# A Mixture-of-Experts Tail: Residual Added in DRAM for Ten Tiles, on VectorE for Six, in Chunks of 2, 4, 4, 4, 2

## The chip, the cores and the metric

The kernel runs on one core of a Trainium2 chip. The metric is the device time of one execution in microseconds (us). A core has five engines that work beside one another: TensorE (PE, matrix products), VectorE (DVE), ScalarE (ACT), GpSimd (POOL) and SyncE (SP, which here only issues DMAs). They share SBUF with 128 partitions, and meet by semaphores. Sixteen DMA engines carry what any of the queues issues.

## What is computed

Tokens are x[4, 512, 256], 2048 rows of 256 in f32. The reference has two residual layers:

```
x = x + tanh(g_xattn) * cross_attention(layernorm(x), ctx)
x = x + tanh(g_ffn)   * moe(layernorm(x))

moe(f):  probs = softmax(f @ gate_W); top 2 of 8 experts, weights made to sum to 1
         out = 0.5 * gelu(f @ shared_W + shared_b)
         out = out + combine[:, e] * (gelu(f @ W1[e] + b1[e]) @ W2[e] + b2[e])   for each e
         mean, var over the 256 columns
         return (out - mean) * rsqrt(var + 1e-5) * gamma + beta
```

The change touches only the last part: the normalisation of the mixture's output, its scale by gamma and tanh(g_ffn), and the sum with x.

## The kernel before

The 2048 tokens are 16 tiles of 128 rows; tile t lies in `X[:, t, :]`, 1 KB per partition. In the attention stage a loop over the tiles updates X in place; its last work on a tile is GpSimd's addition of tanh(g)*beta, counted by the semaphore `x_beta`. So X is complete for all tiles long before the mixture ends.

The shared part of the mixture's output is stored to a DRAM buffer, `acc_rows`, in four stores of four tiles from SP (line 410, semaphores `st_acc`). Behind them SP loads the b2 rows of all experts (line 413, 1 MB). Then the mixture runs over 39 tiles of 128 sorted (token, expert) pairs. For each, GpSimd issues a gather of the rows (`gather`, line 541, two tiles ahead of their use), TensorE transposes and multiplies them, ScalarE and VectorE evaluate GELU, and GpSimd issues a scatter that adds the result to `acc_rows` in DRAM (line 562, semaphores `sc`). All gathers and scatters stand in GpSimd's own order, and each waits for what its slot needs.

When the last scatter has landed, the tail begins. SP issues four loads of `acc_rows` into `F`, four tiles each (line 418). For each chunk k:

- `statistics(k)` on VectorE: four bn_stats (line 1055), four aggregates (line 1058), and the variance with epsilon (line 1060)
- GpSimd raises it to the power -0.5 (line 576)
- `scales(k)` on VectorE: the bias, minus mean times rstd (line 1070)
- ScalarE normalises tile by tile in place (line 759)
- `gain(k)` on VectorE multiplies by tanh(g)*gamma (line 1084)
- `add_residual(k)` on GpSimd adds F to X (line 571), and SP stores X (line 423)

Of the last chunk, two tiles go another way: VectorE centres and scales them (line 1063) and then multiplies by rstd and adds X in one instruction, `finish` (line 1077). VectorE's order is statistics of chunk 0, then for each k: scales(k), statistics(k+1), finish(k), gain(k). GpSimd's order is power 0, power 1, add 0, power 2, add 1, power 3, add 2, add 3. SP waits for the stores at the end.

Of the kernel before, what the change touches and what calls it, by code (L numbers as in the profile page):

```python
# [19 lines left out]
P = 128  # L20
B, S, D = 4, 512, 256
# [6 lines left out]
TILES = TOKENS // P  # L28
TPB = S // P
# [1 line left out]
HC = HID // P  # L31
JC = INNER // P

LAST_BY_DVE = [0, 0, 0, 2]
MTILES = (CHOICES * TOKENS + EXPERTS * (P - 1)) // P
PAIRS = CHOICES * TILES
BANK = 512
# [15 lines left out]
ALU = mybir.AluOpType  # L53
# [4 lines left out]
def build(nc, x, ctx_in, g_xattn, g_ffn, Wq, Wk, Wv, Wo, bo, W1, b1, W2, b2, gate_W, shared_W, shared_b,  # L58
          gamma, beta, out, xn2_dram, acc_dram):
    stack = ExitStack()  # L60
    with stack:
# [3 lines left out]
        def sem(name):  # L65
            return stack.enter_context(nc.semaphore(name))
# [16 lines left out]
        X = sb("X", [P, TILES, D])  # L83
# [135 lines left out]
            sem(n) for n in "xsTl_ready gl_ready yb_ready y_ready gi_ready".split()]  # L219
        eq_ready, pool_oh, etile_ready, xTl_ready = [  # L220
            sem(n) for n in "eq_ready pool_oh etile_ready xTl_ready".split()]
        ld_f = [sem(f"ld_f{k}") for k in range(B)]
        f_last, f_cen, f_norm, f_gam, f_rstd, f_ve, f_pow, f_out, st_out = [
            sem(n) for n in "f_last f_cen f_norm f_gam f_rstd f_ve f_pow f_out st_out".split()]

        dve_waits, pool_waits = sem("dve_waits"), sem("pool_waits")

# [2 lines left out]
        def wait(eng, s, value):  # L230

            if not isinstance(value, int) or value > 0:
                eng.wait_ge(s, value)
# [133 lines left out]
        @block.sync  # L367
        def _(sp):
            def load(q):
                e, v = divmod(q, QUARTERS)  # L370
                low_written(sp, q - 2)
                sp.dma_start(stage_of(q % 2, v), quarter_of(e, v)).then_inc(ldq[q % 2], 16)

            sp.dma_start(ctx_sb[:, :, :], ctx_in.rearrange("b k d -> (b k) d").rearrange("(t p) d -> p t d", p=P)
                         ).then_inc(ld_ctx, 16)
            for k in range(2):
                part = slice(INNER // 2 * k, INNER // 2 * (k + 1))
                sp.dma_start(Wk_sb[:, :, part], Wk[:, part].rearrange("(c p) n -> p c n", p=P)
                             ).then_inc(ld_wk[k], 16)
            sp.dma_start(Wq_sb, Wq.rearrange("(c p) n -> p c n", p=P)).then_inc(ld_wq, 16)  # L380
            for b in range(B):
                sp.dma_start(X[:, TPB * b:TPB * (b + 1), :], x_t[:, TPB * b:TPB * (b + 1), :]).then_inc(ld_x[b], 16)
            load(0)
            load(1)
            sp.dma_start(Wv_sb, Wv.rearrange("(c p) n -> p c n", p=P)).then_inc(ld_wv, 16)
            sp.dma_start(Wo_sb, Wo.rearrange("(j p) n -> p j n", p=P)).then_inc(ld_wo, 16)
            first = QUARTERS * (EARLY + 1)
            for q in range(2, first):
                load(q)


            with sp.Fori(0, B) as b:
                for v in range(QUARTERS):
                    wait(sp, pool_lo, 4 * b + (first + v - 1))
                    sp.dma_start(stage_of(v % 2, v), quarter_of(b + (EARLY + 1), v)).then_inc(ldq[v % 2], 16)
                    i = b * TPB + v
                    wait(sp, xn2_ready, i + 1)
                    sp.dma_start(at(xn2_rows, i), xn2_b[v % 2]).then_inc(st_xn2[v % 2], 16)
                    wait(sp, x2T_ready, i + 1)
                    sp.dma_start(at(XN2T, i), xn2T_b[v % 2][:, :, :].rearrange("p c n -> p (c n)")  # L400
                                 ).then_inc(st_x2T[v % 2], 16)
            for k in range(B):
                if k < 2:
                    q = QUARTERS * EXPERTS - 2 + k
                    low_written(sp, q - 2)
                    sp.dma_start(stage_of(q % 2, q % QUARTERS), quarter_of(EXPERTS - 1, q % QUARTERS)
                                 ).then_inc(ld_last[q % QUARTERS], 16)
                tiles = slice(TPB * k, TPB * (k + 1))
                sp.wait_ge(z_gelu, TPB * (k + 1))
                sp.dma_start(acc_rows[:, tiles, :], XN2T[:, tiles, :]).then_inc(st_acc[k], 16)  # L410
            for k in range(2):
                sp.wait_ge(st_acc[k], 16)
            sp.dma_start(b2_bc, b2.rearrange("e n -> (e n)").partition_broadcast(P)
                         .rearrange("p (e n) -> p e n", e=EXPERTS)).then_inc(ld_b2, 16)
            for s in range(2):
                sp.wait_ge(sc[s], 16 * ((MTILES - s + 1) // 2))
            for k in range(B):
                sp.dma_start(F[:, TPB * k:TPB * (k + 1), :], acc_rows[:, TPB * k:TPB * (k + 1), :]
                             ).then_inc(ld_f[k], 16)
            for k in range(B):  # L420
                sp.wait_ge(f_out, k + 1)
                wait(sp, f_last, sum(LAST_BY_DVE[:k + 1]))
                sp.dma_start(out_t[:, TPB * k:TPB * (k + 1), :], X[:, TPB * k:TPB * (k + 1), :]
                             ).then_inc(st_out, 16)
            sp.wait_ge(st_out, 16 * B)
            sp.wait_ge(pad_acc, 16)

        @block.gpsimd
        def _(pool):
# [135 lines left out]
            mixture_steps(pool, mix)  # L565


            def add_residual(k):
                part = slice(TPB * k, TPB * (k + 1) - LAST_BY_DVE[k])
                pool.wait_ge(f_gam, k + 1)  # L570
                pool.tensor_tensor(X[:, part, :], X[:, part, :], F[:, part, :], ALU.add).then_inc(f_out, 1)

            for k in range(B):
                tiles = slice(TPB * k, TPB * (k + 1))
                pool.wait_ge(f_ve, k + 1)
                pool.tensor_tensor(rstd[:, tiles], nmr[:, tiles], mhalf[:, 0:TPB], ALU.pow).then_inc(f_pow, 1)
                if k >= 1:
                    add_residual(k - 1)
            add_residual(B - 1)

        @block.scalar
        def _(act):
# [170 lines left out]

            mixture_steps(act, mix)

            for k in range(B):
                act.wait_ge(f_rstd, k + 1)
                for t in range(TPB * k, TPB * (k + 1) - LAST_BY_DVE[k]):
                    m = act.activation(F[:, t, :], F[:, t, :], ACT.Identity, bias=nmr[:, t:t + 1],
                                       scale=rstd[:, t:t + 1])  # L760
                m.then_inc(f_norm, 1)

        @block.vector
        def _(dve):
# [280 lines left out]
            mixture_steps(dve, mix)  # L1045


            def own(k):
                return range(TPB * (k + 1) - LAST_BY_DVE[k], TPB * (k + 1))

            def statistics(k):
                tiles = slice(TPB * k, TPB * (k + 1))
                dve.wait_ge(ld_f[k], 16)
                for t in range(TPB * k, TPB * (k + 1)):
                    m = dve.bn_stats(st[:, t, :], F[:, t, :])
                link(m)
                for t in range(TPB * k, TPB * (k + 1)):
                    m = dve.bn_aggr(mv[:, t, :], st[:, t, :])
                link(m)
                dve.tensor_scalar(nmr[:, tiles], mv[:, tiles, 1], LN_EPS * ACC_SCALE ** 2, None, ALU.add  # L1060
                                  ).then_inc(f_ve, 1)
                for t in own(k):
                    dve.scalar_tensor_tensor(F[:, t, :], F[:, t, :], mv[:, t, 0:1], tgam[:, :], ALU.subtract,
                                             ALU.mult).then_inc(f_cen, 1)

            def scales(k):

                tiles = slice(TPB * k, TPB * (k + 1))
                dve.wait_ge(f_pow, k + 1)
                dve.scalar_tensor_tensor(nmr[:, tiles], mv[:, tiles, 0], -1.0, rstd[:, tiles], ALU.mult, ALU.mult  # L1070
                                         ).then_inc(f_rstd, 1)

            def finish(k):
                for t in own(k):
                    dve.wait_ge(f_cen, sum(LAST_BY_DVE[:k + 1]))
                    dve.wait_ge(x_beta, TILES)
                    dve.scalar_tensor_tensor(X[:, t, :], F[:, t, :], rstd[:, t:t + 1], X[:, t, :], ALU.mult,
                                             ALU.add).then_inc(f_last, 1)

            def gain(k):  # L1080
                part = F[:, TPB * k:TPB * (k + 1) - LAST_BY_DVE[k], :]
                n = TPB - LAST_BY_DVE[k]
                dve.wait_ge(f_norm, k + 1)
                dve.tensor_tensor(part, part, tgam[:, :].unsqueeze(1).to_broadcast([P, n, D]), ALU.mult
                                  ).then_inc(f_gam, 1)

            statistics(0)
            for k in range(B):
                scales(k)
                if k + 1 < B:  # L1090
                    statistics(k + 1)
                finish(k)
                gain(k)

        @block.tensor
        def _(pe):
# [279 lines left out]
```

## Time and profile before

| What | Value |
|---|---|
| Median of 3 runs | 538.21 us (536.66 to 538.3) |
| The profiled execution, its own time | 536.22 us |
| Its span, first to last instruction | 534.5 us |
| TensorE busy | 466.5 us (87%) |
| VectorE, ScalarE, GpSimd busy | 333.7, 303.9, 273.4 us |
| Last scatter issued | 497.53 us |
| Tail loads issued | from 501.35 us |
| Last store issued | 527.74 us |

All positions are microseconds from the start of the span. The profiled execution lies 1.7 us above its span, and the median 2.0 us above the profiled execution.

### The profile page before, as it was taken

Reading aid. Unit: us, or ns where it says so; the run is one execution under the profiler, and the core shown is the slowest. Engines: PE = TensorE matmul, PEld = TensorE weight load, DVE = VectorE, ACT = ScalarE, POOL = GpSimd, SP = SyncE. Lnnn points to the kernel's source line nnn. Section 1 sums busy time; section 2 is a strip of 40 time slices with the busy share of each in tenths; the row PEclk is TensorE's granted clock in tenths of the full one; section 3 lists DMA queues with packets and bytes.
Section 4 is the critical chain, followed back from the end, with each engine's and each line's share of the span. In section 5 each row is a group of like instructions: output and inputs, shape, how many; then the busy total and the mean of one; then the engine's idle time right before and its main releaser. Section 6 shows DMA issues by size and latency. Waiting matters only on the chain.

```text
span 534.5 us, 10396 instructions
## 1 busy us (share of the span) xinstructions
PE 466.5 (87%) x2544; PEld 302.6 (57%) x2545; DVE 333.7 (62%) x768; ACT 303.9 (57%) x689; POOL 273.4 (51%) x262
## 2 busy tenths in 40 slices
PE   4898889999999989988999999999999999998000
PEld 4776467777777755545555555555555555554000
DVE  0786757767777449816656666666666666666283
ACT  1698677667677637124545656565656565555040
POOL 4547778778788865512333333333434343342163
PEclk9999989999999995679999999999999999999655
DMA  6944333233233235141222222222222222222423
GB/s 249 370 138 151 104 114 107 83 109 95 91 109 118 89 130 157 39 148 29 43 41 29 41 40 45 39 41 39 39 39 39 39 39 39 39 40 31 132 76 118
DMA packets 35260, 46.23 MB, mean 86 GB/s; under 512 B 3298, under 2 KB 30755, under 8 KB 35107
## 3 DMA queue, kind: packets, MB, share of 16 engines
q1 hardware_dynamic: 26064, 33.82, 19.0%
q0 software_dynamic: 7536, 10.36, 12.0%
q10 hardware_dynamic: 1634, 1.75, 1.1%
q8 instruction: 12, 0.20, 0.1%
q14 instruction: 14, 0.11, 0.1%
HBM read 32.29 MB, written 11.53 MB: 82 GB/s over the span
## 4 chain that ended last, share of the span: by engine, by line
PE 68%; DVE 10%; DMA 7%; ACT 5%; POOL 4%; issue 4%; POOLq 0%; SPq 0%; ACTq 0%; DVEq 0%
PE PS L1332 18%; PE PS L1344 12%; PE PS L1247 9%; PE PS L1322 7%; PE PS L1348 6%; PE PS L1203 4%; DMA AT<-xn_rows,gslot 2%; DMA stage<-L_ffn_W 2%; PE PS L1207 2%; PE PS L1223 2%; PE PS L1301 2%; PE PS L1121 2%; DVE AT L968 2%; POOL WE L294 1%; DMA AT<-acc_rows 1%
## 5 line engine op out<-in xcount | busy, mean ns | idle before, releaser
L737 ACT ACTIVATE AT<-PS,b1T 128x128 f32<-128x128 f32 x312 | 88.6, 366 | 93.9 <-PE PS L1322 93.9
L1332 PE MATMUL PS<-WE,R 128*128 x468 | 108.9, 383 | 0.0
L562 POOL DMA_INDIRECT acc_rows<-AT,sslot x39 | 61.9, 1586 | 88.2 <-DVE AT L1039 88.2
L1011 DVE SCALAR_TENSOR_TENSOR AT<-AT 128x512 f16<-128x512 f32 x78 | 54.0, 692 | 84.4 <-ACT AT L742 84.4
L1344 PE MATMUL PS<-WE,AT 128*128 x312 | 103.7, 379 | 3.2 <-ACT AT L742 1.8
L1348 PE MATMUL PS<-WE,AT 128*128 x312 | 85.1, 273 | 0.4 <-DVE AT L1011 0.2
L541 POOL DMA_INDIRECT AT<-xn_rows,gslot x39 | 38.6, 990 | 90.4 <-DVE gslot L985 80.6
L294 POOL TENSOR_TENSOR WE<-stage,WE 128x1024 f16<-128x1024 f32 (+1 forms) x32 | 69.6, 2180 | 21.3 <-ACT stage L287 20.7
L1332 PEld LDWEIGHTS PS<-WE,R 128*128 128x128 f16 x468 | 46.2, 99 | 48.0 <-issue 2.2
L1247 PE MATMUL PS<-WE,AT 128*128 128x256 f32 (+1 forms) x256 | 60.1, 389 | 0.0
L1022 DVE COPY AT<-PS 128x512 f32<-128x512 f32 x78 | 50.1, 683 | 5.6 <-PE PS L1332 5.6
L1247 PEld LDWEIGHTS PS<-WE,AT 128*128 128x128 f32 x256 | 48.5, 195 | 6.8 <-ACT AT L666 0.2
L742 ACT ACTIVATE AT<-AT 128x512 f16<-128x512 f32 x78 | 49.1, 629 | 2.5
L1344 PEld LDWEIGHTS PS<-WE,AT 128*128 128x128 f16 x312 | 30.5, 98 | 33.6 <-issue 4.8
L1322 PE MATMUL PS<-ident,AT 128*128 128x128 f32 x312 | 42.2, 278 | 3.0 <-issue 2.9
L1322 PEld LDWEIGHTS PS<-ident,AT 128*128 128x128 f32 x312 | 33.9, 141 | 15.0 <-issue 13.7
L286 ACT ACTIVATE WE<-stage 128x1024 f16<-128x1024 f32 (+1 forms) x32 | 33.7, 1053 | 7.1 <-DMA stage<-L_ffn_W 6.9
L487 POOL TENSOR_TENSOR AT<-AT,rinv 128x512 f32<-128x512 f32 x32 | 32.7, 1043 | 6.3 <-DVE rinv L879 6.3
L1348 PEld LDWEIGHTS PS<-WE,AT 128*128 128x128 f16 x312 | 30.5, 98 | 7.9 <-DVE AT L1011 1.2
L1203 PE MATMUL PS<-WE,BUF 128*128 128x512 f16 (+1 forms) x128 | 32.8, 378 | 1.7 <-ACT BUF L603 0.9
L287 ACT ACTIVATE stage<-stage 128x1024 f32<-128x1024 f32 x32 | 33.5, 1047 | 0.0
L858 DVE TENSOR_REDUCE mx<-PS 128x8 f32<-128x512 f32 x32 | 22.1, 690 | 16.2 <-PE PS L1207 15.6
(166 smaller groups left out, 694.8 us busy)
## 6 DMA issues: line engine op xcount, KB each, us to landing
stage<-L_ffn_W SPq DMA_DIRECT2D x30, 512.0 KB, 3.5
X<-x SPq DMA_DIRECT2D x4, 512.0 KB, 12.8
xn_rows<-BUF SPq DMA_DIRECT2D x16, 128.0 KB, 1.7
XR<-BUF SPq DMA_DIRECT2D x16, 128.0 KB, 2.0
acc_rows<-XR SPq DMA_DIRECT2D x4, 512.0 KB, 3.2
AT<-acc_rows SPq DMA_DIRECT2D x4, 512.0 KB, 6.9
out<-X SPq DMA_DIRECT2D x4, 512.0 KB, 2.9
WE<-L_xattn_Wk SPq DMA_DIRECT2D x2, 512.0 KB, 6.9
```

The source lines that it names most:

```text
L294: pool.tensor_tensor(at(W16[:, :, 1, :], k), stage[:, s, :], at(W16[:, :, 0, :], k), ALU.subtract).then_inc(pool_lo, 1)
L562: pool.indirect_dma_start(acc_dram, bass.IndirectOffsetOnAxis(ap=scol[s], axis=0), ys[:, s, :], None, compute_op=ALU.add).then_inc(sc[s], 16)
L737: m = act.activation(g32[:, j, :], PS[:, 2 + h, P * (j % 4):P * (j % 4 + 1)], ACT.Gelu, bias=b1T[:, bass.ds(e * HC + j, 1)], scale=1 / W_S ...
L742: act.activation(g16[:, 0, 4 * h:4 * h + 4, :].rearrange("p j n -> p (j n)"), g32[:, 4 * h:4 * h + 4, :].rearrange("p j n -> p (j n)"), AC ...
L1011: dve.scalar_tensor_tensor(g16[:, 1, part, :].rearrange("p j n -> p (j n)"), g32[:, part, :].rearrange("p j n -> p (j n)"), H_SCALE, g16[: ...
L1022: dve.tensor_copy(h32[:, BANK * h:BANK * (h + 1)], PS[:, h, :]).then_inc(h_ready, 1)
L1203: pe.matmul(S_ps[h], xnT16[u][:, HIGH, c, :], a, start=(c == 0 and w == HIGH), stop=False)
L1247: m = pe.matmul(O_ps, PT[:, v, j, :], at(VO[:, :, j, :], b), start=(j == 0), stop=(j == JC - 1))
L1322: m = pe.transpose(PS[:, 2 + h, P * j:P * (j + 1)], h32[:, c0:c0 + P], ident[:, :])
L1332: m = pe.matmul(PS[:, h, :], xsT16[:, a, c, :], wp, start=(n == 0 and a == HIGH), stop=(n == 3))
L1344: pe.matmul(PS[:, 4, :].rearrange("p (a n) -> p a n", a=2), g16[:, HIGH, j, :], w, start=(j == 0), stop=False, skip_group_check=True)
L1348: m = pe.matmul(PS[:, 4, 0:D], g16[:, LOW, j, :], w[:, 0, :], start=False, stop=(j == HC - 1), skip_group_check=True)
```

## The change

The tail's 16 tiles are cut into five chunks of 2, 4, 4, 4 and 2 tiles. The first three (ten tiles) get their residual in DRAM: SP stores `X` of those tiles to `out` early, right behind the load of b2, and in the tail GpSimd issues DMAs that add the normalised `F` to `out` in DRAM. Of the fourth chunk VectorE adds X to F itself (`residual`). The fifth goes the way that two tiles went before (`centre`, `finish`), with the result in F. GpSimd adds no more rows itself. VectorE's order is now: statistics(k), then centre if k is the last, then scales(k-1), then gain(k-2), for k = 0 to 4; then gain(3), residual(3), finish(4). GpSimd's is power 0, 1, 2, add 0, power 3, add 1, power 4, add 2, where an add is now a DMA.

```diff
-LAST_BY_DVE = [0, 0, 0, 2]
+TAIL = [slice(0, 2), slice(2, 6), slice(6, 10), slice(10, 14), slice(14, 16)]
+ADDED_IN_DRAM = 3
...
@@ sync @@
+            early = slice(0, TAIL[ADDED_IN_DRAM].start)
+            sp.wait_ge(x_beta, early.stop)
+            sp.dma_start(out_t[:, early, :], X[:, early, :]).then_inc(st_x, 16)
             for s in range(2):
                 sp.wait_ge(sc[s], 16 * ((MTILES - s + 1) // 2))
-            for k in range(B):
-                sp.dma_start(F[:, TPB * k:TPB * (k + 1), :], acc_rows[:, TPB * k:TPB * (k + 1), :]
-                             ).then_inc(ld_f[k], 16)
-            for k in range(B):
+            for k, tiles in enumerate(TAIL):
+                sp.dma_start(F[:, tiles, :], acc_rows[:, tiles, :]).then_inc(ld_f[k], 16)
+            late = TAIL[ADDED_IN_DRAM:]
+            for k, tiles in enumerate(late):
                 sp.wait_ge(f_out, k + 1)
-                wait(sp, f_last, sum(LAST_BY_DVE[:k + 1]))
-                sp.dma_start(out_t[:, TPB * k:TPB * (k + 1), :], X[:, TPB * k:TPB * (k + 1), :]
-                             ).then_inc(st_out, 16)
-            sp.wait_ge(st_out, 16 * B)
+                sp.dma_start(out_t[:, tiles, :], F[:, tiles, :]).then_inc(st_out, 16)
+            sp.wait_ge(st_out, 16 * len(late))
+            sp.wait_ge(add_out, 16 * ADDED_IN_DRAM)
@@ gpsimd @@
-            def add_residual(k):
-                part = slice(TPB * k, TPB * (k + 1) - LAST_BY_DVE[k])
+            pool.wait_ge(st_x, 16)
+
+            def add_out_rows(k):
                 pool.wait_ge(f_gam, k + 1)
-                pool.tensor_tensor(X[:, part, :], X[:, part, :], F[:, part, :], ALU.add).then_inc(f_out, 1)
-
-            for k in range(B):
-                tiles = slice(TPB * k, TPB * (k + 1))
+                pool.dma_start(out_t[:, TAIL[k], :], F[:, TAIL[k], :], accum_op=ALU.add).then_inc(add_out, 16)
+
+            for k, tiles in enumerate(TAIL):
                 pool.wait_ge(f_ve, k + 1)
-                pool.tensor_tensor(rstd[:, tiles], nmr[:, tiles], mhalf[:, 0:TPB], ALU.pow).then_inc(f_pow, 1)
-                if k >= 1:
-                    add_residual(k - 1)
-            add_residual(B - 1)
+                pool.tensor_tensor(rstd[:, tiles], nmr[:, tiles], mhalf[:, tiles], ALU.pow).then_inc(f_pow, 1)
+                if 2 <= k < ADDED_IN_DRAM + 2:
+                    add_out_rows(k - 2)
@@ vector @@
+            def centre(k):
+                for t in range(TAIL[k].start, TAIL[k].stop):
+                    dve.scalar_tensor_tensor(F[:, t, :], F[:, t, :], mv[:, t, 0:1], tgam[:, :], ALU.subtract,
+                                             ALU.mult).then_inc(f_cen, 1)
+
             def finish(k):
...
+                tiles = TAIL[k]
+                dve.wait_ge(f_cen, tiles.stop - tiles.start)
+                dve.wait_ge(f_pow, k + 1)
+                for t in range(tiles.start, tiles.stop):
+                    m = dve.scalar_tensor_tensor(F[:, t, :], F[:, t, :], rstd[:, t:t + 1], X[:, t, :], ALU.mult,
+                                                 ALU.add)
+                m.then_inc(f_out, 1)
+
+            def residual(k):
+                dve.wait_ge(f_gam, k + 1)
+                dve.tensor_tensor(F[:, TAIL[k], :], F[:, TAIL[k], :], X[:, TAIL[k], :], ALU.add).then_inc(f_out, 1)
+
+            last = len(TAIL) - 1
+            dve.wait_ge(x_beta, TILES)
+            for k in range(last + 1):
+                statistics(k)
+                if k == last:
+                    centre(k)
+                if k >= 1:
+                    scales(k - 1)
+                if k >= 2:
+                    gain(k - 2)
+            gain(last - 1)
+            residual(last - 1)
+            finish(last)
```

## Rows read from the trace of the kernel before

**Rows 1.** The page: span, and the chain that ended last by engine

```profile
span 534.5 us, 10396 instructions
PE 68%; DVE 10%; DMA 7%; ACT 5%; POOL 4%; issue 4%; POOLq 0%; SPq 0%; ACTq 0%; DVEq 0%
```

**Rows 2.** Timeline of the tail: start us, length us, engine, line, operation [idle before]

```profile
501.35 2.25 SPq L418 DMA_DIRECT2D AT<-acc_rows  x4
505.16 1.41 DVE L1055 BATCH_NORM_STATS2 st<-AT 128x6 f32<-128x256 f32 x4 [7.90 <-DMA AT<-acc_rows]
...
507.27 1.05 POOL L576 TENSOR_TENSOR rstd<-nmr,mhalf 128x4 f32<-128x4 f32 x1 [8.19 <-DVE nmr L1060]
508.35 0.16 DVE L1070 SCALAR_TENSOR_TENSOR nmr<-mv,rstd 128x4 f32<-128x4 f32 x1 [1.17 <-POOL rstd L576]
...
510.65 1.23 DVE L1084 TENSOR_TENSOR AT<-AT,tgam 128x1024 f32<-128x1024 f32 x1
510.66 2.08 POOL L576 TENSOR_TENSOR rstd<-nmr,mhalf 128x4 f32<-128x4 f32 x1 [2.35 <-DVE nmr L1060]
512.72 2.33 POOL L571 TENSOR_TENSOR X<-X,AT 128x1024 f32<-128x1024 f32 x1
512.78 2.29 DVE L1070 SCALAR_TENSOR_TENSOR nmr<-mv,rstd 128x4 f32<-128x4 f32 x1 [0.90 <-POOL rstd L576]
...
515.11 2.07 ACT L759 ACTIVATE AT<-AT,nmr,rstd 128x256 f32<-128x256 f32 x4 [4.49 <-DVE nmr L1070]
...
520.81 0.87 DVE L1063 SCALAR_TENSOR_TENSOR AT<-AT,mv,tgam 128x256 f32<-128x256 f32 x2
...
522.81 2.96 DVE L1077 SCALAR_TENSOR_TENSOR X<-AT,rstd,X 128x256 f32<-128x256 f32 x2
522.89 2.59 POOL L571 TENSOR_TENSOR X<-X,AT 128x1024 f32<-128x1024 f32 x1 [0.73 <-DVE AT L1084]
...
525.69 0.68 DVE L1084 TENSOR_TENSOR AT<-AT,tgam 128x512 f32<-128x512 f32 x1
526.45 1.26 POOL L571 TENSOR_TENSOR X<-X,AT 128x512 f32<-128x512 f32 x1 [0.96 <-DVE AT L1084]
```

**Rows 3.** Timeline behind the last addition: the last store's issue

```profile
527.74 0.37 SPq L423 DMA_DIRECT2D out<-X  x1
```

**Rows 4.** Line 423 by itself: issue to landing of the four stores

```profile
DMA to landing us min/median/max: 2.9/2.9/3.0
```

**Rows 5.** Line 418 by itself: issue to landing of the four loads

```profile
DMA to landing us min/median/max: 3.8/6.9/8.1
```

**Rows 6.** The chain that ended last: third gather, last scatter, second tail load

```profile
238.40 4.23 DMA AT<-xn_rows,gslot
242.67 0.44 PE PS L1301 x2
...
497.53 3.80 DMA acc_rows<-AT,sslot
...
502.13 6.40 DMA AT<-acc_rows
```

**Rows 7.** DMAs that GpSimd issues: ns of the issuing instruction (min/median/max)

```profile
L562 POOL DMA_INDIRECT acc_rows<-AT,sslot x39: 1552/1587/1642, 248.0 to 497.5; - x39
...
L444 POOL DMA_DIRECT2D acc_rows<-R x1: 783/783/783, 5.9 to 5.9; - x1
```

**Rows 8.** Windows: the last scatter, the last store; last columns DMA share, GB/s

```profile
500.00:500.50 0.50, 0.00 (x0) 0.00 (x0) 0.00 (x0) 0.00 (x0) 0.00 (x0) 0.50 0.84 129
...
529.30:529.60 0.30, 0.00 (x0) 0.00 (x0) 0.00 (x0) 0.00 (x0) 0.00 (x0) 0.50 1.03 352
```

**Rows 9.** Line 541 (gathers) by itself: issue to landing of all 39

```profile
DMA to landing us min/median/max: 2.6/2.8/4.7
```

**Rows 10.** Timeline of SP at the start of the mixture, where the early store goes

```profile
234.56 0.43 SPq L413 DMA_DIRECT2D XR<-L_ffn_b  x1
```

**Rows 11.** The page's DMA issues: size and median us to landing

```profile
XR<-L_ffn_b SPq DMA_DIRECT2D x1, 1024.0 KB, 6.3
```

More of the change, by code:

```diff
@@ L221, in build @@
             sem(n) for n in "eq_ready pool_oh etile_ready xTl_ready".split()]
-        ld_f = [sem(f"ld_f{k}") for k in range(B)]
-        f_last, f_cen, f_norm, f_gam, f_rstd, f_ve, f_pow, f_out, st_out = [
-            sem(n) for n in "f_last f_cen f_norm f_gam f_rstd f_ve f_pow f_out st_out".split()]
+        ld_f = [sem(f"ld_f{k}") for k in range(len(TAIL))]
+        f_norm, f_gam, f_rstd, f_ve, f_pow, f_cen, f_out, st_x, add_out, st_out = [
+            sem(n) for n in "f_norm f_gam f_rstd f_ve f_pow f_cen f_out st_x add_out st_out".split()]
         dve_waits, pool_waits = sem("dve_waits"), sem("pool_waits")
@@ L754, in _ @@
             mixture_steps(act, mix)
-            for k in range(B):
+            for k, tiles in enumerate(TAIL[:-1]):
                 act.wait_ge(f_rstd, k + 1)
-                for t in range(TPB * k, TPB * (k + 1) - LAST_BY_DVE[k]):
+                for t in range(tiles.start, tiles.stop):
                     m = act.activation(F[:, t, :], F[:, t, :], ACT.Identity, bias=nmr[:, t:t + 1],
@@ L1045, in _ @@
             mixture_steps(dve, mix)
-            def own(k):
-                return range(TPB * (k + 1) - LAST_BY_DVE[k], TPB * (k + 1))
             def statistics(k):
-                tiles = slice(TPB * k, TPB * (k + 1))
+                tiles = TAIL[k]
                 dve.wait_ge(ld_f[k], 16)
-                for t in range(TPB * k, TPB * (k + 1)):
+                for t in range(tiles.start, tiles.stop):
                     m = dve.bn_stats(st[:, t, :], F[:, t, :])
                 link(m)
-                for t in range(TPB * k, TPB * (k + 1)):
+                for t in range(tiles.start, tiles.stop):
                     m = dve.bn_aggr(mv[:, t, :], st[:, t, :])
@@ L1061, in statistics @@
                                   ).then_inc(f_ve, 1)
-                for t in own(k):
-                    dve.scalar_tensor_tensor(F[:, t, :], F[:, t, :], mv[:, t, 0:1], tgam[:, :], ALU.subtract,
-                                             ALU.mult).then_inc(f_cen, 1)
             def scales(k):
-                tiles = slice(TPB * k, TPB * (k + 1))
+                tiles = TAIL[k]
                 dve.wait_ge(f_pow, k + 1)
@@ L1071, in scales @@
                                          ).then_inc(f_rstd, 1)
-            def finish(k):
[L1074 to L1093, printed above, removed]
+            def gain(k):
+                tiles = TAIL[k]
+                part = F[:, tiles, :]
+                dve.wait_ge(f_norm, k + 1)
+                dve.tensor_tensor(part, part, tgam[:, :].unsqueeze(1).to_broadcast([P, tiles.stop - tiles.start, D]),
+                                  ALU.mult).then_inc(f_gam, 1)
@@ new lines, in centre @@
+            def centre(k):
+                for t in range(TAIL[k].start, TAIL[k].stop):
+                    dve.scalar_tensor_tensor(F[:, t, :], F[:, t, :], mv[:, t, 0:1], tgam[:, :], ALU.subtract,
+                                             ALU.mult).then_inc(f_cen, 1)
+            def finish(k):
+                tiles = TAIL[k]
+                dve.wait_ge(f_cen, tiles.stop - tiles.start)
+                dve.wait_ge(f_pow, k + 1)
+                for t in range(tiles.start, tiles.stop):
+                    m = dve.scalar_tensor_tensor(F[:, t, :], F[:, t, :], rstd[:, t:t + 1], X[:, t, :], ALU.mult,
+                                                 ALU.add)
+                m.then_inc(f_out, 1)
```

## The prediction

> **What bounds the kernel now.** I read four views in this order. The page's chain shows the whole: TensorE holds 68% of it, and the change does not touch TensorE's work, so it can move only what lies behind the last scatter, or what an earlier transfer delays [rows 1]. The timeline of the tail gives the 33 us that are at stake, 501.35 to the span's end at 534.5. VectorE is the pacemaker there, but three times it stands against GpSimd: an instruction of 0.16 us takes 2.29 while GpSimd adds rows, the pair of `finish` takes 2.96 where the similar pair of line 1063 takes 0.87, and GpSimd's power takes 2.08 instead of 1.05 while VectorE multiplies by gamma [rows 2]. The last addition on GpSimd ends at 527.7 and the last store is issued then [rows 2, 3]. It lands 2.9 later, at 530.64, and 3.9 us of the span follow, which I keep as they are [rows 3, 4]. The landings of the loads come next [rows 5, 6], then the rows on GpSimd's DMAs and the start of the mixture, where the early store goes [rows 7 to 11].
>
> **The VectorE path of the new tail.** Landings: before, they came at 505.16 (0.5 MB in), 508.53 (1.0), then 509.9 and 511.2, the last from 503.1 plus 8.1 [rows 2, 5, 6]; the third is an estimate between its neighbours. With chunks of 2, 4, 4, 4, 2 tiles I interpolate by bytes: 504.4, 506.85, 509.2, 510.55, 511.4. Durations from [rows 2]: statistics of four tiles 2.05 on VectorE and the hand-off (505.16 to 507.27, less a gap), of two 1.1; scales 0.2 with its gap; gain 1.23 for four, 0.68 for two; ScalarE 2.07 for four; centre 0.87; power 1.05 (I keep that for two tiles too). Unshown are `residual` and the new `finish`: the first is a two-input f32 instruction over 1024 columns as gain is, so I bound it by gain's 1.23 and by GpSimd's own 2.33 for that sum; the second has line 1063's form, 0.87, between that and 2.96. I take the low values, since GpSimd no longer adds rows.
>
> Then: statistics(0) 504.4 to 505.5, and VectorE waits; statistics(1) 506.85 to 508.9, scales(0) to 509.1; statistics(2) from its landing 509.2 to 511.25, scales(1) and gain(0) to 512.15; statistics(3) to 514.2, scales(2) to 514.4, gain(1) to 515.65; statistics(4) to 516.75, centre to 517.65, scales(3) to 517.85, gain(2) to 519.1. ScalarE's last four tiles run 517.85 to 519.95, so VectorE waits 0.85; gain(3) to 521.2, residual to 522.45, finish to 523.35. The last store is issued at 523.4 and lands at 526.3 by [rows 4]. By VectorE alone the tail is 530.64 - 526.3 = 4.3 us shorter: the blocked 2.1 and 2.1, 1.3 of GpSimd's last addition with its hand-off, less some for the fifth chunk.
>
> **The GpSimd path.** GpSimd loses four additions (the first 2.33, the last 1.26 us) and gains three DMA issues, of 256, 512 and 512 rows of 1 KB, and each stands ahead of a power or behind one. Unshown is how long such an issue takes. The nearest rows are a direct DMA of 128 rows, 0.78, and the accumulating scatter of 128 rows, 1.59 [rows 7]. If rows don't matter, 512 rows cost 0.78; if they are all that matters, 4 x 1.59 = 6.4. I take 2.4 for 512 rows and 1.5 for 256, which is half again the scatter: it is the nearest row in kind, and part of it must be fixed.
>
> With that: power(2) ends at 512.35, add(0) issues to 513.85, power(3) 514.25 to 515.3, add(1) waits for gain(1) and issues 515.7 to 518.1. power(4) meets gain(2), which holds it as [rows 2] show, and ends at 520.1; add(2) issues 520.1 to 522.5. finish needs power(4) only at 522.45. Unshown too is how fast an accumulating transfer runs. The scatter moved 129 GB/s at a share of 0.84, so 150 GB/s at full share; plain stores move 350 [rows 8]. I take 150, with 350 as the other end: 0.5 MB in 3.5 us or 1.5. add(2) starts moving 0.4 behind its issue, at 522.9, and shares the engines with the last two stores, 0.75 MB or 2.2 us: its data are through between 526.4 (shared at no cost) and 528.6 (costs add up). I take 527.5 and 0.4 for the landing: 527.9. So the additions in DRAM end last, and the tail is 2.7 us shorter.
>
> The Trainium skill (DMA: Bandwidth & Descriptors, Anatomy of one DMA) says that a DMA issued by GpSimd costs about 2.0 us plus its bytes at 436 GB/s, and that many descriptors can be emitted before their cost shows. By it add(2), issued at 519.1, would land at an estimated 522.3, the VectorE path would decide, and the sum would be -4.3. No row here has a direct accumulating DMA of this size; the scatter, 0.13 MB in 3.8 us from issue [rows 6], is slower than that rule's estimated 2.3.
>
> **The early store.** It costs no engine time. SP issues 1.25 MB at about 235.1, right behind b2 [rows 10], all rows being ready. b2 (1 MB) lands 6.3 later, at 240.9 [rows 10, 11]; the store needs 1.25 MB / 350 = 3.6 us more, to about 244.5. The third gather is issued at 238.40 into this traffic, lands in 4.23 where the median is 2.8, and TensorE begins its transposes when it lands: it is on the chain [rows 6, 9]. If the gather is through with its rows before the store's begin, nothing changes. If the store costs it as much again as b2 did, it is 4.23 - 2.8 = 1.4 later, and all behind it shifts. I take 0.5. Later gathers are asked for two tiles ahead of their use, with the traffic over, and are covered.
>
> Sum: -2.7 + 0.5 = -2.2 against the profiled execution: span 532.3, time 534.0. The median of the runs stands 2.0 higher, so 538.2 - 2.2 = 536.0.
>
> **The rivals.** A difference of 0.3%, 1.6 us, is about what a measurement can tell from none.
>
> *A: the issues and transfers are cheap.* At 0.78 per issue and 350 GB/s, add(2) is through before the last store, and VectorE's 4.3 counts whole; with 0 for the gather, 533.9. For it speaks that the direct form is half the scatter's price for the same rows; against it, the scatter's slow transfer. Chance 0.2.
>
> *B: my forecast*, a gain of 1.7 to 3.5, 0.3.
>
> *C: the additions in DRAM eat the gain.* At 3.0 us for an issue of 512 rows add(2) issues from 520.1 to 523.1 and lands at 528.5, a net -1.6; from there on it can't be told from no change, and it also can't if the transfers run at 110 GB/s and add up with the stores. Time 537.5. Chance 0.27.
>
> *D: slower, because GpSimd's queue becomes the bound.* What is one mechanism here: each issue grows with its rows, and power(4) and add(2) stand behind add(1). At 4.8 (three times the scatter; 2.4 for 256 rows) add(0) ends at 514.75, gain(1) holds power(3) to 516.7, add(1) ends at 521.5, residual holds power(4) to 523.5, and add(2) issues to 528.3 and lands at 528.7 + 3.5 + 0.35 = 532.55. That is 1.9 later than before, with the gather 2.4: 540.6. It turns into a loss from about 3.8 per issue, and at 6.4 it costs 4.2, or 5.6 with the gather at its worst. For it speaks that the scatter's extra 0.8 us over the direct DMA of as many rows [rows 7] must come from its rows or its kind; against it, that nothing shows an issue growing in proportion. Chance 0.23.
>
> **The chances.** Faster by over 0.3%: A and B, 0.50. Within: C, 0.27. Slower: D, 0.23. The range runs from 533.6 (A, with a little more from the chunks) to 540.6 (D at its middle); what lies beyond is the dearer half of D and a lucky A, together some 0.2. The likeliest case alone spans 534.7 to 536.5.
>
> **What would show it.** Right: GpSimd's three issues take 1 to 1.7 and twice 2 to 3 us; no instruction of VectorE in the tail is stretched by GpSimd; the last store is issued at 523 to 524 (plus the shift); an addition in DRAM lands last, at 527 to 529; the third gather lands 4.3 to 5.6 after its issue. Wrong: issues of over 4 us, with power(4) the wait ahead of `finish`; issues under 1 us, with SP's last store landing last; a third gather over 6 us, or later gathers or scatters slowed by the early store; or statistics(1) waiting past 508, by which the first, smaller chunk would have bought nothing.

## The result, and the profile after

| Kernel | Median us | Ratio to before, 95% interval |
|---|---|---|
| before | 536.27 (10 runs) | 1 |
| changed | 533.51 (10 runs) | 0.9938 (0.9913 to 0.9962) |

The change makes the kernel 0.6% faster, about 3.3 us by the ratio and 2.8 us by the medians. The profiled execution of the changed kernel has a span of 531.5 us against 534.5. These 3.0 us are the difference of two larger numbers, and the rows show both.

First the start of the mixture, from the chain that ended last in the changed kernel (start, length, what). Line 544 is the gather and lines 1314, 1357 and 1361 are the products behind it:

```profile
234.93 3.69 DMA acc_rows<-XR
...
239.58 6.13 DMA AT<-xn_rows,gslot
...
245.76 0.44 PE PS L1314 x2
```

Against [rows 6]: the third gather is issued 1.2 us later, lands in 6.13 instead of 4.23 us, and TensorE goes on at 245.76 instead of 242.67. While it waits the DMA engines carry what is left of b2 and then the early store. The windows show TensorE idle, DMA share and GB/s (columns: window, its length, busy of PE, PEld, DVE, ACT, POOL, granted clock, DMA share, GB/s):

```profile
242.00:243.00 1.00, 0.25 (x2) 0.00 (x0) 0.33 (x1) 0.63 (x1) 0.00 (x0) 1.00 1.14 400
243.00:244.00 1.00, 0.00 (x0) 0.00 (x0) 1.00 (x4) 0.00 (x0) 0.30 (x1) 1.00 1.06 368
244.00:245.00 1.00, 0.00 (x0) 0.00 (x0) 0.62 (x2) 0.00 (x0) 0.64 (x1) 1.00 1.03 375
```

Then, 1.4 us after TensorE has gone on, the granted clock falls for 3.4 us, from 2.4 to 1.2 GHz:

```profile
245.00:247.10 2.10, 1.01 (x6) 0.53 (x7) 0.42 (x1) 0.38 (x1) 0.00 (x0) 1.00 0.57 159
247.20:250.50 3.30, 3.30 (x13) 1.54 (x11) 0.00 (x0) 0.00 (x0) 0.00 (x0) 0.50 0.00 1
```

In the timeline of TensorE (start, length, line, and the idle time before it in brackets) the pause of 3.51 us is seen, and then products that come 0.43 apart where they came 0.22 apart before the fall:

```profile
245.76 0.44 PE L1314 MATMUL PS<-ident,AT 128*128 128x128 f32 x2 [3.51 <-DMA AT<-xn_rows,gslot]
246.53 0.39 PE L1357 MATMUL PS<-WE,AT 128*128 x1 [0.33 <-issue]
246.75 0.27 PE L1361 MATMUL PS<-WE,AT 128*128 x1
...
247.87 0.63 PE L1357 MATMUL PS<-WE,AT 128*128 x1
248.30 0.42 PE L1361 MATMUL PS<-WE,AT 128*128 x1
248.51 0.63 PE L1357 MATMUL PS<-WE,AT 128*128 x1
```

The last scatter is issued at 501.77 instead of 497.53: the mixture ends 4.2 us later.

The tail, in contrast, is 7.2 us shorter: from the last scatter's issue to the span's end 29.8 us (531.5 - 501.77) instead of 37.0. Its timeline, to be held against [rows 2]:

```profile
501.77 1.55 POOL L565 DMA_INDIRECT acc_rows<-AT,sslot  x1 [4.55 <-DVE AT L1041]
...
508.32 0.75 DVE L1054 BATCH_NORM_STATS2 st<-AT 128x6 f32<-128x256 f32 x2 [6.83 <-DMA AT<-acc_rows]
...
510.18 1.41 DVE L1054 BATCH_NORM_STATS2 st<-AT 128x6 f32<-128x256 f32 x4 [0.62 <-DMA AT<-acc_rows]
...
516.09 1.33 POOL L575 DMA_DIRECT2D out<-AT  x1 [0.36 <-issue]
...
518.85 1.33 POOL L575 DMA_DIRECT2D out<-AT  x1
...
519.71 1.98 POOL L579 TENSOR_TENSOR rstd<-nmr,mhalf 128x2 f32<-128x2 f32 x1
...
521.43 1.56 POOL L575 DMA_DIRECT2D out<-AT  x1
522.14 1.23 DVE L1073 TENSOR_TENSOR AT<-AT,tgam 128x1024 f32<-128x1024 f32 x1 [1.01 <-ACT AT L761]
523.40 1.23 DVE L1092 TENSOR_TENSOR AT<-AT,X 128x1024 f32<-128x1024 f32 x1
524.54 0.88 DVE L1086 SCALAR_TENSOR_TENSOR AT<-AT,rstd,X 128x256 f32<-128x256 f32 x2
524.65 1.17 SPq L426 DMA_DIRECT2D out<-AT  x2
```

No instruction of VectorE is stretched any more: `residual` takes 1.23 and `finish` 0.88, where `finish` took 2.96. (GpSimd's power still is: 1.98 for the last two tiles, 0.72 for the first two.) The last store is issued 23.7 us after the last scatter (525.44) instead of 30.2. It lands slower, because the additions in DRAM are still moving. Landings of the three additions (line 575) and of the two last stores (line 426), min, median and max:

```profile
DMA to landing us min/median/max: 4.7/5.9/6.5
```

```profile
DMA to landing us min/median/max: 4.5/4.5/4.6
```

Two windows show how fast these additions run by themselves and how fast the two plain stores run behind them (last column GB/s):

```profile
523.00:525.00 2.00, 0.00 (x0) 0.00 (x0) 1.97 (x4) 0.00 (x0) 0.00 (x0) 0.50 1.20 152
...
527.00:529.00 2.00, 0.00 (x0) 0.00 (x0) 0.00 (x0) 0.00 (x0) 0.00 (x0) 0.50 1.09 357
```

The last thing in both kernels is one that I had not looked at. GpSimd's queue ends with a drain, an instruction that stands behind all of its work. Its recorded start lies ahead of the end of that work, so only where it ends is of use here. Of before, line 61, and of the changed kernel, line 62 (ns of its length, then its start):

```profile
L61 POOLq DRAIN  x1: 7845/7845/7845, 526.4 to 526.4; - x1
```

```profile
L62 POOLq DRAIN  x1: 9902/9902/9902, 521.4 to 521.4; - x1
```

It ends at 534.3 before and at 531.3 after, in both 0.2 us ahead of the span's end. So before the change the end stood 6.5 us behind GpSimd's last addition (527.7) and not behind the last store, which had landed at 530.7.

### The profile page after: what moved, and what is told of

Read it like the earlier page. It is cut to its first block, busy times and chain, and to the rows that moved or that the text cites. A ratio compares the mean times of both kernels' runs of the same rounds, so it can differ in the third digit from the quotient of the medians.

```text
span 531.5 us, 10398 instructions
## 1 busy us (share of the span) xinstructions
PE 468.1 (88%) x2544; PEld 303.1 (57%) x2545; DVE 330.5 (62%) x770; ACT 303.5 (57%) x689; POOL 269.7 (51%) x262
## 4 chain that ended last, share of the span: by engine, by line
PE 68%; DVE 10%; DMA 8%; ACT 5%; issue 4%; POOL 3%; DVEq 0%; ACTq 0%; SPq 0%; POOLq 0%
PE PS L1345 17%; PE PS L1357 12%; PE PS L1260 10%; PE PS L1335 7%; PE PS L1361 6%; PE PS L1216 4%; DMA AT<-xn_rows,gslot 3%; DMA stage<-L_ffn_W 2%; PE PS L1220 2%; PE PS L1236 2%; PE PS L1314 2%; PE PS L1134 2%; DVE AT L970 2%; POOL WE L295 1%; DMA WE<-L_xattn_Wk 1%
## 5 line engine op out<-in xcount | busy, mean ns | idle before, releaser
L1357 PE MATMUL PS<-WE,AT 128*128 x312 | 105.3, 383 | 3.2 <-ACT AT L744 2.3
L1361 PE MATMUL PS<-WE,AT 128*128 x312 | 85.9, 275 | 0.4 <-DVE AT L1013 0.2
```

Source lines behind the costliest of these rows:

```text
L1357: pe.matmul(PS[:, 4, :].rearrange("p (a n) -> p a n", a=2), g16[:, HIGH, j, :], w, start=(j == 0), stop=False, skip_group_check=True)
L1361: m = pe.matmul(PS[:, 4, 0:D], g16[:, LOW, j, :], w[:, 0, :], start=False, stop=(j == HC - 1), skip_group_check=True)
```

## The experiments

All ratios are to the kernel before, with their 95% intervals. The kernels were measured in three groups, each with its own runs of the kernel before: the early store later, the early store alone, the memset behind everything and the last addition on VectorE (median of before 536.36); the early store in the gap, b2 with it, no addition in DRAM, and the memset in the kernel before (536.93); the ten pieces, b2 without additions in DRAM, six tiles, and the first chunk of four (535.53). Within a group the times can be compared directly, which is sharper than by the ratios, because these share one denominator. "Tail" is the time from the last scatter's issue to the span's end in the profile: 37.0 before, 29.8 in the changed kernel. It differs between executions: 36.4 and 36.5 in two other kernels with the old tail (the early store alone, and the memset behind the last addition), and 29.5 to 31.0 in four others with the new one.

**The early store elsewhere.**

```
             sp.wait_ge(x_beta, early.stop)
+            sp.wait_ge(sc[0], 16 * 4)
             sp.dma_start(out_t[:, early, :], X[:, early, :]).then_inc(st_x, 16)
```

> The changed kernel with its early store held back until the fourth scatter of even slot has landed, some 30 us into the mixture. Theory: behind b2 the store delays the third gather, which TensorE waits for, and the clock drops in that pause; held back, the third gather lands in about 4.2 us after its issue as before the change, the mixture starts 3 to 4 us sooner, and the kernel is 3 to 4 us faster than the changed one, some 7 us faster than before (ratio 0.987). Rival: the mixture's later start in the trace is chance between executions, and the store costs the same 1.25 MB wherever it is put: the ratio stays at 0.994.

Ratio 0.9921 (0.9886 to 0.9956); its profiled execution (535.4 us, span 533.6) lies 3.8 above its median. By the ratio it can't be told from the changed kernel. The third gather is mended, 3.84 us. But the store, now issued at 294.04, does the same to the gather beside it. Issued at 294.23 it lands in 5.66 us instead of 2.8 (chain that ended last):

```profile
294.23 5.66 DMA AT<-xn_rows,gslot
```

The next scatter follows after 8.9 instead of 6.4 us (timeline of GpSimd):

```profile
297.22 1.59 POOL L566 DMA_INDIRECT acc_rows<-AT,sslot  x1 [2.00 <-DVE AT L1042]
300.62 0.99 POOL L545 DMA_INDIRECT AT<-xn_rows,gslot  x1 [1.81 <-PE PS L1315]
306.15 1.59 POOL L566 DMA_INDIRECT acc_rows<-AT,sslot  x1 [4.54 <-DVE AT L1042]
```

TensorE's pause there was 1.71 us, and no fall of the clock followed it. (That execution has a fall of 3.4 us at 497.65 instead, with no pause of 2 us or more ahead of it. The last scatter then follows 7.3 us after the one ahead of it, where it follows after 6.1 in the changed kernel; that is a part of why this execution lies above the median.)

Neither theory had it right: the place matters, but the middle of the mixture is no free place. A gather is asked for two tiles ahead, and that is not enough against 1.25 MB in one piece.

**The early store alone, in the kernel before.**

```
+            sp.wait_ge(x_beta, 10)
+            sp.dma_start(out_t[:, 0:10, :], X[:, 0:10, :]).then_inc(st_x, 16)
...
+            sp.wait_ge(st_x, 16)
```

> The kernel before with the early store alone: X of ten tiles goes to the output right behind b2 and is overwritten by the tail's stores. Theory: 3 to 4 us slower than before (ratio 1.006 to 1.008), third gather landing in about 6.1 us, a fall of the granted clock behind it. Rival: under 1 us slower, third gather as before.

Ratio 1.0066 (1.0038 to 1.0094), 3.5 us slower. The third gather again (chain):

```profile
239.64 6.33 DMA AT<-xn_rows,gslot
```

The clock falls at the same place, at 247 us, behind a pause of 3.80 us. With the store in the gap (the next experiment) it does not. One window of each, the store alone first:

```profile
248.00:250.00 2.00, 2.00 (x7) 0.91 (x6) 0.00 (x0) 0.00 (x0) 0.00 (x0) 0.50 0.00 0
```

```profile
248.00:250.00 2.00, 2.00 (x12) 1.03 (x10) 0.69 (x1) 1.95 (x6) 1.64 (x1) 1.00 0.00 0
```

The cost of the early store is shown: 3.5 us, with no other part of the change present.

**The early store where SP waits anyway.** SP issues it before it waits for the last part of the shared output, at 218.4 us.

```
             for k in range(B):
...
+                if k == B - 1:
+                    early = slice(0, TAIL[ADDED_IN_DRAM].start)
+                    sp.wait_ge(x_beta, early.stop)
+                    sp.dma_start(out_t[:, early, :], X[:, early, :]).then_inc(st_x, 16)
                 sp.wait_ge(z_gelu, TPB * (k + 1))
...
-            early = slice(0, TAIL[ADDED_IN_DRAM].start)
-            sp.wait_ge(x_beta, early.stop)
-            sp.dma_start(out_t[:, early, :], X[:, early, :]).then_inc(st_x, 16)
```

> The changed kernel with its early store issued ahead of the wait for the last store to acc_rows, some 15 us sooner (about 219 us), where SP waits and little is moved. Theory: what hurt was the collision with the third gather, and in the mixture's middle the collision with another gather; here there is none. The third gather lands about 4.2 us after its issue, the clock doesn't drop at 247, and the kernel is 3 to 4 us faster than the changed one, 6.5 to 7.5 us faster than before (ratio 0.987). Rival: 1.25 MB of early store cost 2 us or more wherever they are put: ratio 0.992.

Ratio 0.9858 (0.9822 to 0.9893), 7.6 us faster than before. The third gather lands in 4.01, the last scatter is issued at 497.08, and the tail is 30.5. As the theory had it.

**The early store in ten pieces through the mixture.**

```
-            sp.dma_start(out_t[:, early, :], X[:, early, :]).then_inc(st_x, 16)
+            for t in range(early.stop):
+                sp.wait_ge(sc[0], 16 * (t + 2))
+                sp.dma_start(out_t[:, t, :], X[:, t, :]).then_inc(st_x, 16)
...
-            pool.wait_ge(st_x, 16)
+            pool.wait_ge(st_x, 16 * 10)
```

> The changed kernel with the early store cut into ten stores of one tile (128 KB, about 0.4 us of the DMA engines), each held back until one more scatter of even slot has landed, so that one goes out every two mixture tiles. Theory: one store of 1.25 MB fills the DMA engines for 4 us and delays what the mixture waits for, while 0.4 us at a time disappear in the slack of a mixture tile: ratio 0.986 as with the store in the gap. Rival: each of the ten collides, 0.2 to 0.4 us each: 0.990 or more.

Ratio 0.9902 (0.9865 to 0.9938). That is the rival's figure, and 0.986 lies just outside the interval. The rest speaks for the theory: no scatter is late in the profile (from first to last scatter 249.6 us; before 249.55, with the store in the gap 249.0), the span is 527.5 with a tail of 29.6, and the median of 529.71 is within 0.5 us of the 529.22 with the store in the gap. It stays unsettled whether the ten pieces cost anything.

**GpSimd's drain: a memset behind everything.**

```
+            pool.wait_ge(st_out, 16 * 2)
+            pool.memset(pad_row[:, :], 0.0)
```

> The changed kernel with one small memset on GpSimd behind the landing of the last store. Theory: GpSimd's drain at the program's end takes at least 6.5 us from GpSimd's last work on, and sets the end of the span: the memset at 530 puts the end to 536.5 or later, so the kernel is some 5 us slower than the changed one. Rival: the drain only waits for what is in flight, the span ends some 1.5 us behind the last landing, and the kernel is under 0.5 us slower.

Ratio 0.9993 (0.9971 to 1.0015), 2.9 us slower than the changed kernel. The drain sets the end, so the rival falls. But it took 3.9 us and not 6.5:

```profile
L62 POOLq DRAIN  x1: 3907/3907/3907, 528.8 to 528.8; - x1
```

**GpSimd's last addition given to VectorE, in the kernel before.**

```
-            add_residual(B - 1)
...
+            dve.tensor_tensor(X[:, part, :], X[:, part, :], F[:, part, :], ALU.add).then_inc(f_last, 1)
```

> The kernel before with GpSimd's last addition (two tiles, 1.26 us) given to VectorE, about 0.7 us there, so that GpSimd's last work ends near 525.5 and the last store is issued near 527.1 instead of 527.74. Theory of the drain: the end follows GpSimd's last work by 6.6 to 6.8 us and moves from 534.5 to about 532.3, a gain of 2.2 us. Rival, a fixed 3.9 us behind the last landing: a gain of 0.6 us.

Ratio 0.9964 (0.994 to 0.9988), 1.9 us faster; the tail is 34.4 instead of 37.0. GpSimd's last work ends at 523.15 and the drain 6.5 later:

```profile
L61 POOLq DRAIN  x1: 9173/9173/9173, 520.5 to 520.5; - x1
```

The last store landed at 527.8 and the span ended at 529.9, 2.1 us behind it and not 3.9, so the rival falls. The drain's theory gave a gain of 2.2 and is borne out.

**A memset behind the last addition, in the kernel before.**

```
             add_residual(B - 1)
+            pool.memset(pad_row[:, :], 0.0)
```

> The kernel before with one small memset on GpSimd behind its last addition. The drain lasted 6.5 us behind an addition and 3.8 behind a memset. Theory: its length goes by the instruction ahead of it, so it ends at 531.6, SP's wait for the store (530.7) and the barrier decide, and the kernel is 2 us faster than before (ratio 0.9963). Rival: the 6.5 us count from the addition, or from the end of GpSimd's work in any case: no change, or 0.1 us more.

Ratio 0.9991 (0.9964 to 1.0017): my theory of the instruction's kind falls. The memset ended at 526.81 and the drain at 533.34, 6.5 us behind the work as before.

**No addition in DRAM at all.** VectorE adds X to the first four chunks.

```
                 if k >= 2:
                     gain(k - 2)
+                    residual(k - 2)
...
-            pool.wait_ge(st_x, 16)
...
-                if 2 <= k < ADDED_IN_DRAM + 2:
-                    add_out_rows(k - 2)
```

> The changed kernel without the early store and without additions in DRAM: VectorE adds X to all of the first four chunks, and SP stores each chunk. Theory: VectorE gets 3.1 us more (0.7 and twice 1.23), the last store lands 2.9 instead of 4.5 us after its issue, and the mixture starts 3.4 us sooner: some 2 us faster than the changed kernel, ratio 0.990. Rival: it is the additions in DRAM that buy the tail's gain, and without them the kernel is no faster than the changed one: 0.994 or more.

Ratio 0.9856 (0.9819 to 0.9893), the same as with the early store well placed (0.9858), with a tail of 30.1 against 30.5. VectorE's 3.1 us more are paid for by the faster landing and by the end: the drain is over (527.5) before the last store has landed (529.3), and the span ends 0.4 us behind that landing instead of 1.6.

**b2 in the same gap,** with ten tiles added in DRAM, and then with none.

```
-            for k in range(2):
-                sp.wait_ge(st_acc[k], 16)
-            sp.dma_start(b2_bc, ...).then_inc(ld_b2, 16)
...
+                if k == B - 1:
+                    for j in range(2):
+                        sp.wait_ge(st_acc[j], 16)
+                    sp.dma_start(b2_bc, ...).then_inc(ld_b2, 16)
```

> The same, with the load of b2 moved there too, ahead of the early store. Theory: the third gather then meets only the last store to acc_rows and lands in 2.8 to 3.3 us after its issue, 1 to 1.4 us sooner, which TensorE gets in full: ratio 0.985. Rival: the two transfers, 2.25 MB, reach into the first two gathers or hold up the last store to acc_rows, and the gain over the early store alone is nothing.

> VectorE adds X to all of the first four chunks, no early store, no addition in DRAM, and b2 is loaded ahead of the last store to acc_rows. From the two runs that it joins (0.9856, and 0.003 from the move of b2): ratio 0.983, the same as with the additions in DRAM. If the additions in DRAM are worth anything beside a well placed b2, it is 1 us or more slower than that: 0.985.

Ratios 0.9828 (0.9793 to 0.9863) and 0.9849 (0.9808 to 0.989). With ten tiles in DRAM the move of b2 can be compared within its group: 527.5 against 529.22 with the early store alone in the gap, and the runs hardly overlap (526.47 to 528.11, 528.02 to 529.9). It is worth some 1.6 us here, and the third gather lands in 3.36 us instead of 4.01. With no addition in DRAM the third gather took 3.72. That kernel belongs to another group, and whether ten tiles in DRAM or none is better isn't told apart.

**Six tiles in DRAM instead of ten,** with b2 and the early store in the gap.

```
-ADDED_IN_DRAM = 3
+ADDED_IN_DRAM = 2
...
+                if k - 2 >= ADDED_IN_DRAM:
+                    residual(k - 2)
```

> b2 and the early store in the gap, but only six tiles (the first two chunks) added in DRAM; VectorE adds X to the third chunk too. Theory: VectorE gets 1.23 us more; the additions are through before the last stores, which land 2.9 instead of 4.4 us after their issue, and GpSimd ends early, so that its drain no longer stands behind SP's last wait (1.25 us): 1.3 us faster than with ten tiles in DRAM, ratio 0.980. Rival: the 1.23 us on VectorE count alone, ratio 0.985.

Ratio 0.9797 (0.976 to 0.9834), the fastest of all, 10.9 us faster than before (median 523.74). The tail is 27.2. Against ten tiles in DRAM (0.9828, another group) the intervals overlap. Against none, with b2 in the same place and in the same group, it is 2.8 us faster by the medians (523.74 against 526.55), and only one of its six runs reaches into the other's. So additions in DRAM can be worth something: here the last of them lands at 517.5, ahead of the last store's issue at 518.4. The stores of the last three chunks land at their old speed:

```profile
DMA to landing us min/median/max: 2.9/2.9/3.7
```

and the drain (to 520.8) ends ahead of SP's last wait (521.3):

```profile
L62 POOLq DRAIN  x1: 8904/8904/8904, 511.9 to 511.9; - x1
```

**A first chunk of four tiles.**

```
-TAIL = [slice(0, 2), slice(2, 6), slice(6, 10), slice(10, 14), slice(14, 16)]
+TAIL = [slice(0, 4), slice(4, 7), slice(7, 10), slice(10, 14), slice(14, 16)]
```

> The changed kernel with the early store in the gap and chunks of 4, 3, 3, 4, 2 tiles instead of 2, 4, 4, 4, 2; ten tiles in DRAM as before. Theory of the first chunk: its landing comes 0.8 to 1 us later, and the wait between it and the second goes; the tail is 0.3 to 1 us longer (ratio 0.987 against 0.9858). Rival: the small first chunk carries the tail's gain, 2 us or more: 0.990.

Ratio 0.9873 (0.9833 to 0.9913) against 0.9858 with chunks of 2, 4, 4, 4, 2; the tail is 30.0 against 30.5. The small first chunk has no effect that these runs can show.

## Why the prediction was wrong

It forecast the right side, and the size roughly: 2.2 us against 3.3. That is luck: the early store costs 3 us more than its term and the tail gains 4.5 us more than its term (7.2 where I had 2.7), and the two errors nearly cancel. Nor is it these that put the time, 533.51, 0.09 us below the range. That was the base: I added 2.0 us because the median of three runs stood that much above the profiled execution, and ten runs put it at 536.27, 0.05 above. From 538.2 a gain of 3.3 would have lain inside. What failed in the working is this.

- **The early store: predicted +0.5, bounded at +1.4.** This is the first step that failed. It costs 3.5 us by itself, in the kernel before. I let the delay be at most what b2 had added. In fact the gather's delay was near the length of the transfer beside it: beside 4 us of store it took 5.7 to 6.3 us, here and in the middle of the mixture. A third gather over 6 us was one of my signs of being wrong, and it came. A fall of the clock followed TensorE's pause, which I had not thought of. In the trace, the last scatter is 4.24 later; 0.85 of it is already there when the last store to `acc_rows` is issued (234.93 against 234.08), a position that differs from 232.2 to 235.7 in the profiled executions whatever the kernel. Of the other 3.4, the gather's issue is 0.3, its landing 1.9, and the slower stretch behind it 1.2. "Later gathers are covered" fell with it.
- **"3.9 us of the span follow, which I keep as they are."** The second step that failed, and the one that mattered most for the tail. They were not fixed but GpSimd's drain, 6.5 us behind its last addition. The change ends GpSimd's work sooner; from the last landing (530.7 before, 529.9 after) to the end it was 3.8 us and is now 1.6. That is 2.2 us. In the kernel before, moving one addition of 1.26 us off GpSimd gained 1.9.
- **The VectorE path: predicted -4.3 us at the last landing.** Measured from the last scatter, the last store is issued at 23.7 us where I had 25.9, and it was 30.2. 0.9 of the difference is the second chunk, which landed 8.4 us behind the last scatter where my interpolation had 9.3 (the first at 6.5 for 6.9, the last at 12.4 for 13.9; I had read them from one execution). 0.4 more is gained by the time the third chunk's statistics begin, and 0.9 behind that, where hand-offs overlap. `residual` and `finish` were right (1.23, 0.88 for 1.23, 0.87). That the last stores land 1.5 us slower beside the additions I had not counted against them. The statistics of the second chunk began at 510.18, which is 505.9 when the later last scatter is taken off, so my sign against the small first chunk (past 508) did not come; yet the run with a first chunk of four shows no gain by it.
- **The additions in DRAM.** The issues take 1.33 for 256 rows, 1.33 and 1.56 for 512, where I had 1.5 and 2.4, and for 384 rows 1.33 and 1.54: rows hardly count, and rival D falls. The Trainium skill (DMA: Bandwidth & Descriptors, Anatomy of one DMA) has this right, that many descriptors can be emitted before their cost shows. Its 2.0 us plus bytes at 436 GB/s, an estimated 2.6 and 3.2, does not hold for them: they land in 4.7, 5.9 and 6.5. (For that estimate the prediction had add(2) issued at 519.1, while its own working has 520.1; nothing hangs on the 1 us.) My 150 GB/s, taken from a scatter, was near: 152 between 523 and 525. I had them landing last, at 30.4 us from the last scatter; they land at 26.1, 2.0 ahead of the last store. Yet they do set the end, by the drain. My reason for giving them weight was right and its mechanism wrong.
- **What carried the gain.** The tail's 7.2 us are 6.5 at the last store's issue and 2.2 at the end, less 1.5 for the landing. Told by the drain, which sets the end in both kernels: GpSimd's last addition ended 30.2 us behind the last scatter, and the drain 6.5 later; now the last addition in DRAM lands at 26.1 and the drain ends 3.4 later. The additions in DRAM aren't needed for it: without them the ratio is 0.9856, though with six tiles more is to be had. What the faster kernels share is that GpSimd adds no rows itself: its additions stood on the path, stretched VectorE's instructions, and held the drain. They share VectorE's new order too, and no run has the one without the other, so how much of the 6.5 us each gave is argued and not shown.

## What to carry to other kernels

Look at what ends the program, too: an engine that ends late can set the end through its drain, past every landing, and then the last store is not the path. A transfer that is "free" because its engine is idle still takes the DMA engines; before it goes beside latency-bound gathers, look for a stretch in which nobody waits for a landing (shown here), or cut it up (not settled here). When two parts of a change are undone one at a time, a small gain may turn out as a large gain and a large loss.

## What the runs showed of the hardware

- GpSimd's drain at the end lasts until 6.5 us behind its last elementwise work in the six kernels without an addition in DRAM (6.53 to 6.55, a trailing memset included). In the seven kernels that end with an addition in DRAM it ended 3.4 us behind that one's landing (3.40 in six: 527.90 and 531.30 in the changed kernel; 3.36 with six tiles, 517.49 and 520.85). Behind a lone memset, 6.8 us after any other work, it was 3.8. What it does in that time stays open.
- A transfer that adds in DRAM moved about 150 GB/s where a plain one moves 350: 0.5 MB landed 5.9 to 6.5 us after its issue, and up to 6.9 in the other kernels.
- Beside a plain transfer of 1.25 MB, a gather of 128 rows landed in 5.7 to 6.3 us instead of 2.8. The third gather, beside b2 without that store, took 3.7 to 4.2.
- A pause of TensorE of 3.5 to 3.8 us was followed by 3.4 us at 1.2 GHz in the changed kernel, in the same kernel with the memset, and in the kernel before with the store alone. With the store in the gap it did not come, nor behind the pause of 1.71 us in the middle of the mixture. At the start of the mixture a fall of 6.8 us stood behind a pause of only 2.1 to 2.3 us in eight of the profiled executions, and one execution had a fall of 3.4 us with no pause of 2 us ahead. So that the long pause is the cause is argued, not shown.
